# Splitting the experts' list of a mixture-of-experts kernel into 64 blocks of 512 slots and 8 parts of 256

**Profile.** How to read it: one execution, slowest core, us unless ns; L and a number is a source line. 1 busy time by engine, 2 the same in 40 slices (tenths; PEclk the granted TensorE clock), 3 DMA queues, 4 the chain that set the end, 5 groups by cost and what they waited for, 6 DMA issues and landing times. The chain is left out here.

```text
span 5974.2 us, 98072 instructions
## 1 busy us (share of the span) xinstructions
PE 5320.7 (89%) x32868; PEld 4397.5 (74%) x32868; DVE 3529.0 (59%) x5720; ACT 2846.7 (48%) x4642; POOL 2429.5 (41%) x1947
## 2 busy tenths in 40 slices
PE   6988898998998999889899899879999999999975
PEld 4766676776676777667677677668888888888864
DVE  4456556556655755655665575556666666666642
ACT  2334343433433434333444343337666666776642
POOL 2332442433433334143343343334555556555540
PEclk9999999999999999999999999989999999999986
DMA  5863334324424423332432442434444444444339
GB/s 170 243 196 108 125 108 126 122 82 147 145 77 138 140 83 130 115 129 90 133 119 75 150 136 81 131 99 135 159 144 154 159 153 159 158 152 134 112 99 405
DMA packets 514858, 824.21 MB, mean 138 GB/s; under 512 B 53197, under 2 KB 375318, under 8 KB 512400
## 3 DMA queue, kind: packets, MB, share of 16 engines
q1 hardware_dynamic: 457360, 698.98, 36.2%
q0 software_dynamic: 39680, 86.67, 4.4%
q10 hardware_dynamic: 17408, 33.56, 1.5%
HBM read 510.92 MB, written 331.11 MB: 141 GB/s over the span
## 5 line engine op out<-in xcount | busy, mean ns | idle before, releaser
L572 POOL TENSOR_TENSOR toep<-dwt,pwt 128x512 f32<-128x512 f32 x512 | 687.4, 1349 | 982.3 <-PE V L727 952.2
L1437 PE MATMUL H<-rowt,w 128*128 128x512 f32 x3408 | 838.4, 403 | 59.3 <-ACT hid L1506 51.6
L1449 PE MATMUL Y<-w,hid 128*128 128x256 f32 x6816 | 820.0, 280 | 0.0
L1437 PEld LDWEIGHTS H<-rowt,w 128*128 128x128 f32 x3408 | 644.9, 192 | 230.2 <-ACT hid L1506 72.3
L1449 PEld LDWEIGHTS Y<-w,hid 128*128 128x128 f32 x6816 | 807.5, 188 | 0.1
L672 PE MATMUL G<-xn,wq 128*128 128x512 f32 x1536 | 687.0, 603 | 32.3 <-DVE grid L1093 14.3
L727 PE MATMUL V<-conv_hi_a,toep_hi_a 128*128 128x256 f32 x2048 | 623.1, 304 | 87.1 <-issue 87.1
L727 PE MATMUL V<-conv_in,toep_hi_a 128*128 128x256 f32 x2048 | 597.5, 292 | 0.0
L672 PEld LDWEIGHTS G<-xn,wq 128*128 128x128 f32 x1536 | 288.7, 193 | 384.4 <-issue 330.8
L727 PEld LDWEIGHTS V<-conv_hi_a,toep_hi_a 128*128 128x128 f32 x2048 | 397.3, 194 | 118.7 <-issue 118.1
L1396 POOL TENSOR_TENSOR res<-res,val 128x1024 f32<-128x1024 f32 x71 | 301.8, 4251 | 374.0 <-DVE val L1542 372.4
(11 more groups left out here) (205 smaller groups left out, 11478.4 us busy)
## 6 DMA issues: line engine op xcount, KB each, us to landing
spill<-grid SPq DMA_DIRECT2D x192, 578.0 KB, 2.8
conv_in<-spill SPq DMA_DIRECT2D x384, 289.0 KB, 4.2
w1s<-in_w SPq DMA_DIRECT2D x71, 1024.0 KB
w2s<-in_w SPq DMA_DIRECT2D x71, 1024.0 KB, 5.9
xt<-in_x SPq DMA_DIRECT2D x128, 512.0 KB, 3.9
slots<-q SPq DMA_DIRECT2D x81, 536.0 KB, 10.0
rows<-slots SPq DMA_DIRECT2D x71, 536.0 KB, 3.6
q_rows<-qe SPq DMA_DIRECT2D x128, 256.0 KB, 2.5
```

Of the source, the lines that this page charges most:

```text
L572: nc.gpsimd.tensor_tensor(matrices(n // 2)[0][:, n % 2, :, :].rearrange("p q (c s) -> p q c s", c=8), dwt[:, t_ % 2, g, :].rearrange("p (q ...
L1437: last = mm(Hb[f % 4][:, :], w1[par][hw][:, k, 128 * f:128 * f + 128], rowt[par][hx][:, k, :], start=k + hw + hx == 0, stop=k + hw == 2)
L1449: last = mm(Yb[i][:, 256 * (j % 2):256 * (j % 2) + 256], hid[par][hh][:, f, 128 * j:128 * j + 128], w2[par][hw][:, f, :], start=f + hh + h ...
```

**Old kernel.**

- median of 3 runs: 5971.23 us (5954.09 to 5973.67)
- the profiled execution, its time and span: 5976.05 us, 5974.2 us
- TensorE matmul, weight load (share of the span): 89%, 74%
- VectorE, ScalarE, GpSimd: 59%, 48%, 41%
- mean granted TensorE clock: 0.958
- second layer's matmuls, first and last start: 4059.2 us, 5772.7 us

**Task.**

```python
logits = x @ gate_w + gate_b                      # x = layer norm of t, T = 32768, D = 256, E = 8
probs = softmax(logits); idx = argmax(probs); prb = probs[idx]
C = ceil(1.25 * T / E)                            # 5120 slots for each expert
pos = running count of the tokens of the same expert; kept = pos < C
buf = zeros((E, C, D)).at[idx, pos].set(x)        # dispatch
hmid = relu(einsum('ecd,edf->ecf', buf, w1) + b1) # F = 1024
ybuf = einsum('ecf,efd->ecd', hmid, w2) + b2
t = t + nan_to_num(ybuf[idx, pos] * (prb * kept))
```

**Modification.** The list has 72 steps: 64 of 512 slots and 8 of 256 slots. `fulls` counts each expert's blocks that need all 512 slots (more than 256 tokens in the block), `ones_` its last block if at most 256 tokens are in it; the first 64 steps go through the full blocks, and, from step 64 on, two steps go to one block that is left over of the full ones, or one step to a last half block. Steps of 256 slots have the same weight loads and weight splits, and half the columns, rows or tiles everywhere else. `steps` now loops over 56 steps and unrolls the first 4 and the last 14 (with the drain). The calculation of the list has more VectorE instructions, of which pairs share a wait.

```diff
-NIT = QUADS + NE - 1
+NIT = QUADS + NE
+PART = TILE // 2
...
+            also(V.tensor_scalar(less, carry[:, :], float(PART), None, ALU.subtract))
+            also(V.tensor_tensor(grid3(filled, NE), column(less).to_broadcast([128, NE, NSB]), grid3(c_["block_at"], NE),
+                                 ALU.is_gt))
...
+            also(V.tensor_tensor(ones_, count, fulls, ALU.subtract))
...
+            then(V.scalar_tensor_tensor(halves, at_one, 2.0, halves, ALU.mult, ALU.min))
+            also(V.scalar_tensor_tensor(keep[:, 0, QUADS:NIT], who[:, QUADS:NIT], float(NE - 1), who_one, ALU.min, ALU.min))
+            then(V.tensor_scalar(keep[:, 1, QUADS:NIT], halves, float(2 * NE * NSB), None, ALU.min))
...
         def steps(eng, step):
 
-            last = NIT - 2 - (NIT - 2) % 4
+            last = QUADS - 2 - (QUADS - 2) % 4
...
+        def tiles(n, off=0):
+
+            return 4 if n is None or n + off < QUADS else 2
+
+        def moved(q):
+
+            return q * 64 if not isinstance(q, int) else 64 * min(q, QUADS // 2) + 32 * max(q - QUADS // 2, 0)
...
-            def load_rows(m, par):
+            def load_rows(m, par, nj):
...
-                sp.dma_start(rows[par][:, :, :], D["slots"][bass.ds(listed(1, m) * TILE, TILE), :]
-                             .rearrange("(p j) d -> p j d", j=4))\
+                sp.dma_start(rows[par][:, 0:nj, :], D["slots"][bass.ds(listed(1, m, nj == 4) * (128 * nj), 128 * nj), :]
+                             .rearrange("(p j) d -> p j d", j=nj))\
...
-                            last = mm(Hb[f % 4][:, :], w1[par][hw][:, k, 128 * f:128 * f + 128], rowt[par][hx][:, k, :],
+                            last = mm(Hb[f % 4][:, 0:128 * nj], w1[par][hw][:, k, 128 * f:128 * f + 128],
+                                      rowt[par][hx][:, k, 0:128 * nj],
...
-                    for j in range(2 * i, 2 * i + 2):
+                    for j in range(nj // 2 * i, nj // 2 * i + nj // 2):
+                        at = 256 * (j - nj // 2 * i)
...
-                        A(act_out[:, f % 4, :], Hb[f % 4][:, :], ACT.Relu, bias=b1[par][:, f:f + 1])
-                        A(hid[par][0][:, f, :], Hb[f % 4][:, :], ACT.Relu, bias=b1[par][:, f:f + 1]).then_inc(h_out[f % 4], 1)
+                        A(act_out[:, f % 4, 0:128 * tiles(n)], Hb[f % 4][:, 0:128 * tiles(n)], ACT.Relu, bias=b1[par][:, f:f + 1])
+                        A(hid[par][0][:, f, 0:128 * tiles(n)], Hb[f % 4][:, 0:128 * tiles(n)], ACT.Relu, bias=b1[par][:, f:f + 1])\
+                            .then_inc(h_out[f % 4], 1)
```

More of the change, by code:

```diff
@@ L42 @@
 for _name, _n in (("ident", 128), ("gmask", 128), ("gm16", 16), ("carry0", NE), ("rev", NE),
-                  ("slot_id", 4), ("block_at", NE * NSB), ("upto", NE * NE), ("step", NIT)):
+                  ("slot_id", 4), ("block_at", NE * NSB), ("upto", NE * NE), ("step", NIT), ("odd", NE), ("nth", NE), ("expert", NE)):
     CON[_name] = (_at, _at + _n)
@@ L1231, in _, with also, then @@
             here = [0]
-            def then(ins):
+            def also(ins):
                 here[0] += 1
                 ins.then_inc(sched_link, 1)
+            def then(ins):
+                also(ins)
                 dve.wait_ge(sched_link, here[0])
@@ L1240, in _ @@
             line = lambda a: a.rearrange("p (o n) -> p o n", o=1)
-            full_, upto = kt[:, 0:NE * NSB], kt[:, 128:128 + NE * NE]
-            count, ends = kt[:, 256:256 + NE], kt[:, 272:272 + NE]
+            begun, filled = kt[:, 0:NE * NSB], kt[:, 128:128 + NE * NSB]
+            upto, upto_one = kt[:, 256:256 + NE * NE], kt[:, 320:320 + NE * NE]
+            count, fulls, ones_, ends, ends_one, less = [kt[:, 384 + 16 * n:392 + 16 * n] for n in range(6)]
             past, base = kt[:, 512:512 + NIT * NE], kt[:, 1536:1536 + NIT * NE]
+            past_one, mine = kt[:, 2304:2304 + NE * NE], kt[:, 2432:2432 + NE * NE]
@@ L1244, in _ @@
             who, begin = kt[:, 2560:2560 + NIT], kt[:, 2688:2688 + NIT]
-            then(V.tensor_tensor(grid3(full_, NE), column(carry[:, :]).to_broadcast([128, NE, NSB]), grid3(c_["block_at"], NE),
+            who_one, at_one, halves = [kt[:, 2816 + 16 * n:2824 + 16 * n] for n in range(3)]
+            also(V.tensor_scalar(less, carry[:, :], float(PART), None, ALU.subtract))
+            then(V.tensor_tensor(grid3(begun, NE), column(carry[:, :]).to_broadcast([128, NE, NSB]), grid3(c_["block_at"], NE),
@@ L1246, in _ @@
                                  ALU.is_gt))
-            then(V.tensor_reduce(column(count), grid3(full_, NE), AX.X, ALU.add))
-            then(V.tensor_tensor(grid3(upto, NE), line(count).to_broadcast([128, NE, NE]), grid3(c_["upto"], NE), ALU.mult))
+            also(V.tensor_tensor(grid3(filled, NE), column(less).to_broadcast([128, NE, NSB]), grid3(c_["block_at"], NE),
+                                 ALU.is_gt))
+            then(V.tensor_reduce(column(count), grid3(begun, NE), AX.X, ALU.add))
@@ L1249, in _ @@
+            then(V.tensor_reduce(column(fulls), grid3(filled, NE), AX.X, ALU.add))
+            also(V.tensor_tensor(ones_, count, fulls, ALU.subtract))
+            then(V.tensor_tensor(grid3(upto, NE), line(fulls).to_broadcast([128, NE, NE]), grid3(c_["upto"], NE), ALU.mult))
+            also(V.tensor_tensor(grid3(upto_one, NE), line(ones_).to_broadcast([128, NE, NE]), grid3(c_["upto"], NE), ALU.mult))
             then(V.tensor_reduce(column(ends), grid3(upto, NE), AX.X, ALU.add))
+            also(V.tensor_reduce(column(ends_one), grid3(upto_one, NE), AX.X, ALU.add))
@@ L1250, in _ @@
             then(V.tensor_tensor(grid3(past, NIT), column(c_["step"]).to_broadcast([128, NIT, NE]),
                                  line(ends).to_broadcast([128, NIT, NE]), ALU.is_ge))
-            then(V.tensor_tensor(grid3(base, NIT), grid3(past, NIT), line(ends).to_broadcast([128, NIT, NE]), ALU.mult))
+            also(V.tensor_tensor(grid3(base, NIT), grid3(past, NIT), line(ends).to_broadcast([128, NIT, NE]), ALU.mult))
+            also(V.tensor_tensor(grid3(past_one, NE), column(c_["nth"]).to_broadcast([128, NE, NE]),
+                                 line(ends_one).to_broadcast([128, NE, NE]), ALU.is_ge))
@@ L1253, in _ @@
             then(V.tensor_reduce(column(who), grid3(past, NIT), AX.X, ALU.add))
[L1254 to L1258, removed]
+            also(V.tensor_reduce(column(begin), grid3(base, NIT), AX.X, ALU.max))
@@ new lines, in _ @@
+            then(V.tensor_reduce(column(who_one), grid3(past_one, NE), AX.X, ALU.add))
+            also(V.tensor_tensor(begin, c_["step"], begin, ALU.subtract))
+            then(V.tensor_tensor(grid3(mine, NE), line(c_["expert"]).to_broadcast([128, NE, NE]),
+                                 column(who_one).to_broadcast([128, NE, NE]), ALU.is_equal))
+            also(V.scalar_tensor_tensor(begin, who, float(NSB), begin, ALU.mult, ALU.add))
+            then(V.tensor_tensor(grid3(mine, NE), grid3(mine, NE), line(fulls).to_broadcast([128, NE, NE]), ALU.mult))
@@ new lines, in _ @@
+            also(V.scalar_tensor_tensor(halves, begin[:, QUADS:NIT], 2.0, c_["odd"], ALU.mult, ALU.add))
+            then(V.tensor_reduce(column(at_one), grid3(mine, NE), AX.X, ALU.add))
+            also(V.tensor_scalar(keep[:, 0, 0:QUADS], who[:, 0:QUADS], float(NE - 1), None, ALU.min))
+            then(V.scalar_tensor_tensor(at_one, who_one, float(NSB), at_one, ALU.mult, ALU.add))
+            also(V.tensor_scalar(keep[:, 1, 0:QUADS], begin[:, 0:QUADS], float(NE * NSB), None, ALU.min))
+            then(V.scalar_tensor_tensor(halves, at_one, 2.0, halves, ALU.mult, ALU.min))
@@ L1331, in _, with listed @@
             sp.dma_start(ident[:, :], D["con"][:, CON["ident"][0]:CON["ident"][1]]).then_inc(id_in, 16)
-            def listed(kind, m):
+            def listed(kind, m, four=True):
                 cell = keep[0:1, kind, m:m + 1] if isinstance(m, int) else keep[0:1, kind, bass.ds(m, 1)]
-                return sp.value_load(cell, min_val=0, max_val=(NE - 1, NE * NSB)[kind])
+                return sp.value_load(cell, min_val=0, max_val=(NE - 1, NE * NSB if four else 2 * NE * NSB)[kind])
             def load_w1(m, par):
@@ L1367, in step @@
                 if is_block(n, 2):
-                    load_rows(m + 2, par)
+                    load_rows(m + 2, par, tiles(n, 2))
                 if is_block(n, 0):
@@ L1391, in step @@
                     hold(pool, rows_in[par], q * 16 + 16)
-                    nc.gpsimd.tensor_copy(pick[four][:, :], rows[par][:, :, CH + NE]).then_inc(picked, 1)
+                    nc.gpsimd.tensor_copy(pick[four][:, 0:tiles(n)], rows[par][:, 0:tiles(n), CH + NE]).then_inc(picked, 1)
                 if is_block(n, -2):
-                    hold(pool, res_in[par], q * 64)
+                    hold(pool, res_in[par], moved(q))
                     hold(pool, clean, m - 1)
-                    nc.gpsimd.tensor_tensor(res[par][:, :, :], res[par][:, :, :], val[par][:, :, :], ALU.add).then_inc(added, 1)
```

(96 more changed lines are left out.)

6 lines of the change are left out of this document (3 added, 3 removed).

**Estimate beforehand.** TensorE was taken as the limit in the experts. A 53 us gain in the steps (181 to 128), plus 8 in the drain, less 2 for the list, made 59 us: 5912 us predicted, range 5893 to 5935 us.

**Effect.** Change in run time: -0.55%.

After the change the kernel takes 5937.49 us, the median of 6 runs (5923.3 to 5945.67), against 5968.86 us before (6 runs). The ratio is 0.9945, with a 95% interval of 0.9927 to 0.9963: it is faster by 0.55%, some 33 us, a bit over half of the 59 us forecast, and outside the range. In a later comparison the same kernel had 0.9935 (0.9917 to 0.9953), some 39 us.

What follows compares the result with a forecast made beforehand.

Steps and rivals of the forecast that it cites:

- Full steps: In the experts, a full block takes about 24.2 us on TensorE; the 7 steps removed come to 169 us.
- Half steps: In the experts, seven half steps, the mixed border step and a last second layer take 128 us against 181, gaining 53.
- the chain from one first layer to the next: In a half step, first layer 6.5 us, last relu, copies, scaling, weight copy and subtraction add to about 15 us.
- The other side: Loads, weight splits and GpSimd's waits hold half steps at 24.2 us, giving 5995 us; slower by over 0.3%: chance 0.03.
- Drain: After the steps, about 24 us with TensorE nearly empty; half the elements there give some 8 us more gain.
- List calculation: The longer calculation of the step list costs about 2 us.

**Why the prediction was right in its direction and wrong in its size.**

*The main cause of the measured outcome.* Seven full steps went and eight half steps came, and the half steps cost more than half a step: the stretch from step 64 to the last second layer fell from 181 to 186 us to 156 to 162 us, about 24 us, and the drain from about 36 to 23 us. That makes the 33 to 39 us that were measured. What held the half steps up, beyond what the forecast had counted, is above all the w2 load: SyncE issues it behind the rows load, which waits until GpSimd has finished the gathers of the step before and has made its copy of the rows' token numbers (`pick`). It came out as late as 21.8 us after the w1 load in front of it; ScalarE then waited up to 14.7 us for it, with the next block's relus behind the wait, and TensorE up to 10.3 us for ScalarE. With the w2 load put ahead of the rows in the half steps alone, TensorE's waits for the relus in the stretch fell from 25.6 us (13.1 us in a second profile) to 1.6 us, and the stretch took 147 us. The kernel's ratio was then 0.9903 (0.9873 to 0.9932), in place of 0.9945 (0.9927 to 0.9963) and 0.9935 (0.9917 to 0.9953); these intervals overlap, so it is the stretch and its waits that show the effect, not the whole time. With that order, without the half steps' gathers and scatters and with an eighth of the weights loaded, the stretch took 133 us, and the kernel 0.9899 (0.9883 to 0.9916).

*Full steps, right.* The forecast took 24.2 us for a full step and 181 us for the stretch that goes; measured were 185.5 and, with more steps unrolled, 180.8 us. (The 1.4 us of idle time that it named are those of four blocks, not of one; its sum does not use them.)

*Half steps, wrong: the step that failed.* The prediction said that the chain from one first layer to the next is about 15 us a half step, 128 us for the whole stretch. That chain held matmuls, relus, copies, scaling and weight splits on TensorE, ScalarE and VectorE, and took for granted that the weights had landed. They hadn't. The steps came to 14 to 16 us and 21 to 29 us in turn in one profile and to 15 to 21 us in the other, and the stretch to 162 and 156 us, some 30 us more than forecast. The chain that set the pace ran over two steps: from one step's relus through scaling, GpSimd's add, scatters, gathers and `pick`, the rows load and the w2 load to the relus of the step after next, 35.5 and 35.7 us a turn in the two profiles, where two steps of the forecast take 30 us. The forecast's own chain was sized about rightly: with the loads and GpSimd's transfers out of the way a steady half step took 14.0 us and the stretch 133 us. The relus were taken as somewhat slower than TensorE (two at 0.42 us each against 0.72 us; the row that it named gives 0.44 us); they ran at 0.36 us from start to start, and the first layer took 5.7 us and not 6.5.

*The sign was in the trace before.* ScalarE already waited for the w2 load in nearly every full step. The page of before has, for the copies of w2 in all 71 steps:

```profile
L1479 ACT ACTIVATE w<-w2s 128x2048 fp32r<-128x2048 f32 x71 | 135.9, 1914 | 485.5 <-DMA b<-in_b 485.5
```

In the stretch 5500 to 5748 us of before, about ten steps, the view of waits has, for ScalarE and for TensorE:

```profile
ACT w L1479 <- DMA b<-in_b: 64.2, 9, 10.1
```

```profile
PE H L1437 <- ACT hid L1506: 7.2, 3, 3.1
```

That is some 7 us a step, of which TensorE felt 7 us in ten steps, since a second layer of 11.6 us stood over the wait. With a second layer of 5.9 us half of that cover went, and the wait came through. The prediction read the idle time of the engine that set the pace, and not the waits that lay hidden under it.

*The other side, not met.* It was said that loads, splits and GpSimd's waits could hold a half step at a full one's 24.2 us, for 5995 us. That mechanism is the one that acted, but mostly in every second step, and at about 20 us on the mean over the eight (162/8).

*Drain, mis-sized.* Forecast was a gain of 8 us, measured were some 12 to 14 us (from 35.3 and 36.4 to 22.5 and 23.8). The forecast took the drain as 24 us, the length of the row that it read; up to the last stage's first matmul it was 35 us.

*List calculation, right and without effect.* It took 5.2 us on VectorE before and 7.3 us after, the 2 us of the forecast. But from the end of the last token's rank to the first w1 load 16.9 us passed before and 17.0 us after: it was hidden, and cost nothing.

*The clock.* The four longest stalls ahead of or within a first layer in the profile after (4.6 to 10.3 us) were each followed by matmuls at the lower clock level. The 48 first-layer matmuls that began at 5642.43 us behind an idle time of 4.6 us took 8.59 us; the same 48 took 5.72 us from 5683.07 us on. The table by stretch of after (the clock is the third number from the end) has the level in the first, 1.2 GHz at 0.50 and 2.4 GHz at 1.00:

```profile
5642.40:5646.40 4.00, 3.98 (x18) 3.98 (x19) 4.00 (x1) 1.67 (x4) 3.12 (x2) 0.50 0.48 151
5646.40:5648.40 2.00, 2.00 (x12) 2.00 (x11) 1.97 (x8) 1.28 (x4) 1.69 (x2) 0.50 0.61 230
5648.40:5651.00 2.60, 2.60 (x24) 2.60 (x24) 1.58 (x4) 2.46 (x8) 1.99 (x3) 1.00 0.01 0
```

So such a stall cost 2 to 3 us on top of itself (24 matmuls behind the other three took 4.9 to 5.5 us in place of 3.0), which the forecast had not counted. The Trainium skill, in "TensorE: Matmul & The Clock Gate", Part 1, says that the throttled state is the default and that activity releases it; these rows agree, with 0.50 behind the idle time and 1.00 further on in the same matmuls.

What stays open: how the rest of the excess, from 147 to 133 us, divides between GpSimd's pick and the transfer of the loads, which the run with all reliefs took away together (6.4 us of TensorE's waits at 147 us were for the rows); and whether the same reordering would gain in the full steps, which was not tried.

**What to carry to other kernels.**

When a step is made smaller, list everything in it that does not shrink, and look for the waits in the profile that are hidden today under the work that does: a wait of 7 us that cost TensorE under 1 us a step under 11.6 us of matmuls set the pace under 5.9. On a queue that issues in order, as SyncE's does here, a load inherits every wait of the transfers in front of it; put the load whose buffer is free ahead of the one that waits for another engine's progress. And take more than one profile before a difference between two stretches of the same code is explained.

**What was not expected of the hardware.**

The same 64 full steps took between 1558 and 1580 us in eight profiled executions (before, after and the six runs), with the same instructions on blocks of the same size in them; why is not shown. And three quite different reliefs of one chain (an earlier issue, no transfers on GpSimd, smaller loads) gave nearly the same time, 5920 to 5922 us, while together their ratio was 0.9899 against 0.9903, 0.991 and 0.9906, within the intervals of one another, though the stretch itself fell further, from 142 to 147 us down to 133 us.
